# Attention stage of a hybrid layer: 64-row halves, a two-batch stagger, and the split of q and k on GpSimd

**Profile.** How to read it: one execution, slowest core, us unless ns; L and a number is a source line. 1 busy time by engine, 2 the same in 40 slices (tenths; PEclk the granted TensorE clock), 3 DMA queues, 4 the chain that set the end, 5 groups by cost and what they waited for, 6 DMA issues and landing times. The chain is left out here.

```text
span 621.6 us, 10785 instructions
## 1 busy us (share of the span) xinstructions
PE 517.1 (83%) x4132; PEld 294.9 (47%) x4132; DVE 311.6 (50%) x793; ACT 273.6 (44%) x470; POOL 155.1 (25%) x152
## 2 busy tenths in 40 slices
PE   4988998886599999991568898997987599999991
PEld 3754565533455656540244545545432255656551
DVE  4556778865352222215759686866823343222222
ACT  1756464631231751220156856666666232752110
POOL 6662558574105320005200000000000105320005
PEclk9989999998599999996679998998999899999997
DMA  6005232320492221002000000000000002231004
GB/s 228 1 23 158 85 128 72 131 93 13 181 410 107 86 78 51 18 26 69 0 2 1 1 1 1 2 0 1 1 1 1 1 1 78 89 98 43 25 27 135
DMA packets 24566, 38.32 MB, mean 62 GB/s; under 512 B 4544, under 2 KB 20672, under 8 KB 23488
## 3 DMA queue, kind: packets, MB, share of 16 engines
q1 hardware_dynamic: 22976, 33.38, 15.6%
q0 software_dynamic: 1536, 4.20, 2.1%
HBM read 25.63 MB, written 9.83 MB: 57 GB/s over the span
## 5 line engine op out<-in xcount | busy, mean ns | idle before, releaser
L867 ACT ACTIVATE att_probs<-att_sT 128x512 f32<-128x512 f32 x96 | 56.2, 598 | 34.9 <-PE att_sT L943 28.3
L457 PE MATMUL ffn_pd<-down_sb,ffn_hT 128*128 128x256 f32 x256 | 61.3, 382 | 2.8 <-ACT ffn_hT L401 2.7
L442 PE MATMUL ffn_gu<-gate_up_sb,ffn_xgT 128*128 128x512 f32 x128 | 58.3, 598 | 0.0
L442 PE MATMUL ffn_gu<-gate_up_sb,ffn_xnT 128*128 128x512 f32 x128 | 57.8, 594 | 0.0
L396 ACT ACTIVATE ffn_sg<-ffn_gu 128x512 f32<-128x512 f32 x36 | 21.7, 602 | 73.1 <-PE ffn_gu L442 61.1
L457 PEld LDWEIGHTS ffn_pd<-down_sb,ffn_hT 128*128 128x128 f32 x256 | 46.4, 190 | 13.9 <-issue 5.3
L252 DVE COPY ffn_xgT<-ffn_px 128x256 f32<-128x256 f32 x20 | 8.5, 425 | 77.5 <-PE ffn_px L531 77.5
L401 ACT ACTIVATE ffn_hT<-ffn_pt 128x512 f32<-128x512 f32 x36 | 21.5, 598 | 57.7 <-PE ffn_pt L554 57.7
L258 DVE TENSOR_TENSOR ffn_h<-ffn_sg,ffn_gu 128x512 f32<-128x512 f32 x36 | 24.7, 685 | 43.9 <-ACT ffn_sg L396 43.9
L780 DVE TENSOR_REDUCE att_top<-att_pf 128x2 f32<-128x512 f32 x64 | 40.5, 683 | 7.3 <-PE att_pf L928 6.9
L225 POOL DMA_INDIRECT ffn_yback<-slots_y,ffn_slot x16 | 15.5, 971 | 111.1 <-DMA slots_y<-ffn_yout 106.8
(11 more groups left out here) (292 smaller groups left out, 1035.3 us busy)
## 6 DMA issues: line engine op xcount, KB each, us to landing
gate_up_sb<-gate_up SPq DMA_DIRECT2D x6, 1024.0 KB, 4.9
down_sb<-down SPq DMA_DIRECT2D x1, 4096.0 KB, 20.9
gate_up_sb<-gate_up SPq DMA_DIRECT2D x1, 3072.0 KB, 11.0
ffn_xg<-slots_x SPq DMA_DIRECT2D x20, 128.0 KB, 2.0
slots_y<-ffn_yout SPq DMA_DIRECT2D x20, 128.0 KB, 1.7
slots_x<-zeros SPq DMA_DIRECT2D x1, 2176.0 KB, 8.8
gate_up_sb<-ssd_xdt SPq DMA_DIRECT2D x128, 16.0 KB, 1.8
ffn_rest_x<-slots_x SPq DMA_DIRECT2D x14, 128.0 KB, 2.2
```

Source lines behind the costliest of these rows:

```text
L442: mm = pe.matmul(gu[u][:, cols], lhsT(k), W["gate_up"][:, e, k, cols], start=(k == 0), stop=(k == KD - 1))
L457: mm = pe.matmul(pd[:, 0:D], hT[u][:, k, :], W["down"][:, e, k, :], start=(k == 0), stop=(k == KF - 1))
L867: act.activation(probs[g % PB][:, :], sT[g % SB][:, :], ACT.Exp).then_inc(probs_ready, 1)
```

**Old kernel.**

| | us |
|---|---|
| median of 3 runs | 621.68 |
| the profiled execution | 623.39 |
| its span in the profile | 621.6 |
| granted TensorE clock over the span | 0.944 |
| PE / DVE / ACT / POOL busy | 517.1 / 311.6 / 273.6 / 155.1 |
| attention: first normalise to the next stage's first instruction | 293.8 to 491.6 |
| attention: first and last exponential | 327.6 and 484.3 |

**Reference program.**

```python
q, k = _apply_rope(q, cos, sin), _apply_rope(k, cos, sin)
k, v = jnp.repeat(k, rep, axis=1), jnp.repeat(v, rep, axis=1)
scores = jnp.einsum('bhtd,bhsd->bhts', q, k) / math.sqrt(HD)
scores = scores + mask[None, None, :, :]
attn = jax.nn.softmax(scores, axis=-1)
y = jnp.einsum('bhts,bhsd->bhtd', attn, v)
x = x + y.transpose(0, 2, 1, 3).reshape(B, T, D) @ wo.T
```

**Modification.** Two heads' scores are computed as two matmuls of 64 rows each, one on the upper and one on the lower half of TensorE's rows, into two banks; k is no longer held with zeros, and the causal mask is added in 64-row pieces. The row maxima reach the transposed q by a transpose of their own and six DMAs per tile, in place of the second transpose and copy of q. The rotation and split of q and k, and the copy of V, move to GpSimd for all tiles but the first; ScalarE copies the projection out of PSUM for it. Buffers of q and k are doubled, and fronts start up to two batches ahead. Scores have four PSUM banks; o, yT and wo join the front in a ring of three. The weighing of V lags three slots in place of one, and its stationary operand is 9 columns wide, not 32. The core of the diff:

```diff
-        SB, FB, LAG, QUAD = 2, 4, 1, 4
-        PB = 2 * QUAD - 1
+        SB, FB, LAG, QUAD = 4, 3, 3, 4
+        PB = 8
...
-        qs = sb("qs", [P, TS, H, ROWS], BF16)
-        ks = sb("ks", [P, TS, HKV, ROWS], BF16)
-        qTa = sb("qTa", [P, G * REP, L], BF16)
-        qTb = [sb(f"qTb{i}", [P, G, REP, L], BF16) for i in range(2)]
-        kz = [sb(f"kz{i}", [P, G, HALF, L], BF16) for i in range(2)]
-        V = [sb(f"V{i}", [P, TS, HKV, 32]) for i in range(3)]
+        raw = sb("raw", [P, QKV])
+        qs = [sb(f"qs{i}", [P, TS, H, ROWS], BF16) for i in range(2)]
+        ks = [sb(f"ks{i}", [P, TS, HKV, ROWS], BF16) for i in range(2)]
+        qT = [sb(f"qT{i}", [P, G * REP, L], BF16) for i in range(2)]
+        max_parts = sb("max_parts", [P, 3, HALF, G * REP], BF16)
+        max_rows = sb("max_rows", [3 * H, TS, P], BF16)
+        kT = [sb(f"kT{i}", [P, G, L], BF16) for i in range(2)]
+        V = [sb(f"V{i}", [P, TS, HKV, HD + 1]) for i in range(3)]
...
-        SLOTS = range(-1, B * NU + LAG + 4)
...
+        SLOTS = range(-5, B * NU + LAG + 12)
...
+        def pairs_at(first, step, count):
+            return [first + int(step * (m // 2)) for m in range(count)]
...
-            ("xnT", 0, "act", [-1], [5], [-2], [-3]),
-            ("xnT", 1, "act", [-1], [5], [0], [-2]),
-            ("qkv", 0, "dve", [-1], [6], [-1], [-1]),
-            ("qkv", 1, "dve", [-1], [8], [4], [1]),
-            ("kT", 0, "act", [-1], [8], [1], [1]),
-            ("qTa", 0, "act", [-1, -1], [8, 9], [3, 3], [2, 2]),
-            ("kT", 1, "act", [-1], [13], [6], [5]),
-            ("qTa", 1, "act", [-1, -1], [11, 12], [6, 7], [5, 5]),
-            ("max0", 0, "dve", [-1] * 8, two_to_a_slot(13, 8),
-             [4, 5, 5, 6, 6, 7, 7, 8],
-             [2, 3, 3, 4, 4, 5, 5, 6]),
-            ("qTb", 0, "act", [-1, -1], [19, 19], [10, 12], [11, 13]),
-            ("max1", 1, "dve", two_to_a_slot(-1, 16), two_to_a_slot(18, 16),
-             [8, 9, 9, 10, 11, 11, 12, 13, 13, 14, 15, 15, 16, 16, 16, 17],
-             [7, 8, 8, 9, 10, 10, 11, 12, 12, 13, 14, 14, 15, 16, 16, 17]),
-            ("qTb", 1, "act", [7, 7], [26, 26], [21, 22], [20, 20]),
+            ("xnT", 0, "act", [-5], [-5], [-13]),
+            ("xnT", 1, "act", [-5], [-5], [-9]),
+            ("qkv", 0, "act", [-5], [-4], [-11]),
+            ("qkv", 1, "act", [-5], [-4], [-5]),
+            ("kT", 0, "act", [-4], [4], [-1]),
+            ("qTa", 0, "act", [-4, -4], [4, 5], [-1, 0]),
+            ("max0", 0, "dve", pairs_at(-3, 0, 8), pairs_at(6, 1, 8), pairs_at(2, 2, 8)),
+            ("kT", 1, "act", [-3], [6], [4]),
+            ("qTa", 1, "act", [-3, -3], [6, 7], [9, 10]),
+            ("rows", 0, "act", [-2], [19], [11]),
+            ("max1", 1, "dve", pairs_at(-1, 1, 16), pairs_at(13, 1.5, 16), pairs_at(13, 1.5, 16)),
+            ("rows", 1, "act", [6], [26], [26]),
         ]
-        SEQ = [(kind, nb, t, m, who, g + (max(nb, 1) - 1) * NU)
-               for nb in range(B) for kind, t, who, *slots in FRONT for m, g in enumerate(slots[min(nb, 3)])]
+        SEQ = [(kind, nb, t, m, "dve" if (kind, nb, t) == ("qkv", 0, 0) else who, g + (max(nb, 1) - 1) * NU)
+               for nb in range(B) for kind, t, who, *slots in FRONT for m, g in enumerate(slots[min(nb, 2)])]
+        for e, q in ENDS.items():
+            tile = (q // (2 * TS), q // 2 % TS)
+            SEQ.append(("o", *tile, q % 2, "dve", e + 3))
+            if q % 2:
+                SEQ.append(("yT", *tile, 0, "dve", e + 5))
+                SEQ.append(("wo", *tile, 0, "dve", e + 11))
...
-        NORM_AT = {-1: [1], **{(b - 1) * NU - 3: [b] for b in range(2, B)}}
...
+        NORM_AT = {-5: [1], **{(b - 2) * NU + 4: [b] for b in range(2, B)}}
...
+        @block.sync
+        def _(sp):
+            for b in range(B):
+                for t in range(TS):
+                    sp.wait_ge(*take_no(place("rows", b, t, 0)))
+                    for r in range(3 * HALF):
+                        row = ROWS * (r % HALF) + TYPES * HD + r // HALF
+                        sp.dma_start(qT[b % 2][row:row + 1, :, t * P:(t + 1) * P],
+                                     max_rows[G * REP * r:G * REP * (r + 1), t, :]).then_inc(max_rows_placed[t], 16)
+        def rotate(eng, own, done, src, t):
...
+            eng.tensor_tensor(ropeA[:, :], src[:, 0:QK], cosT, ALU.mult).then_inc(done, own.step())
+            eng.tensor_tensor(rb[:, :, 0], qk[:, :, 1], sn[:, :, 0], ALU.mult).then_inc(done, own.step())
+            eng.tensor_tensor(rb[:, :, 1], qk[:, :, 0], sn[:, :, 1], ALU.mult).then_inc(done, own.step())
+        def split(eng, own, done, b, t):
...
+            eng.tensor_copy(parts[:, 0, :], ropeA[:, :]).then_inc(done, own.step())
...
+            eng.tensor_tensor(ropeB[:, :], ropeA[:, :], parts[:, 0, :], ALU.subtract).then_inc(done, own.step())
...
+            eng.tensor_copy(parts[:, 1, :], ropeB[:, :]).then_inc(done, own.step())
...
+            eng.tensor_tensor(parts[:, 2, :], ropeB[:, :], parts[:, 1, :], ALU.subtract).then_inc(parts_ready, 1)
...
+            if b >= 1:
+                q1 = parts[:, 0, 0:H * HD].rearrange("p (h d) -> p h d", d=HD).unsqueeze(2).broadcast_to([P, H, 3, HD])
+                eng.tensor_copy(q[:, :, 0:3 * HD].rearrange("p h (r d) -> p h r d", d=HD), q1).then_inc(done, own.step())
+            q2 = parts[:, 1, 0:H * HD].rearrange("p (h d) -> p h d", d=HD).unsqueeze(2).broadcast_to([P, H, 2, HD])
+            eng.tensor_copy(q[:, :, 3 * HD:5 * HD].rearrange("p h (r d) -> p h r d", d=HD), q2).then_inc(done, own.step())
+            eng.tensor_copy(q[:, :, 5 * HD:6 * HD], parts[:, 2, 0:H * HD].rearrange("p (h d) -> p h d", d=HD)).then_inc(done, own.step())
+            kp = parts[:, :, H * HD:QK].rearrange("p r (h d) -> p h r d", d=HD)
+            eng.tensor_copy(k[:, :, 0:3 * HD].rearrange("p h (r d) -> p h r d", d=HD), kp).then_inc(done, own.step())
+            eng.tensor_copy(k[:, :, 3 * HD:5 * HD].rearrange("p h (r d) -> p h r d", d=HD), kp[:, :, 0:2, :]).then_inc(done, own.step())
+            eng.wait_ge(done, own.n)
+            eng.tensor_copy(k[:, :, 5 * HD:6 * HD], kp[:, :, 0, :]).then_inc(rows_ready, 1)
...
+                for t in range(TS):
+                    if (b, t) == (0, 0):
+                        continue
+                    pool.wait_ge(*take_no(place("qkv", b, t, 0)))
+                    pool.wait_ge(parts_ready, TS * b + t)
+                    if b >= 3:
+                        pool.wait_ge(pv_done, (b - 2) * NU)
+                    pool.tensor_copy(V[b % 3][:, t, :, 0:HD], raw[:, QK:QKV].rearrange("p (h d) -> p h d", d=HD)).then_inc(split_step, own.step())
+                    rotate(pool, own, split_step, raw, t)
+                    pool.wait_ge(split_step, own.n)
+                    pool.tensor_tensor(ropeA[:, :], ropeA[:, :], ropeB[:, :], ALU.add).then_inc(raw_used, 1)
+                    pool.wait_ge(raw_used, TS * b + t)
+                    split(pool, own, split_step, b, t)
...
+                    rotate(dve, own, dve_done, src, t)
                     dve.wait_ge(dve_done, own.n)
                     dve.tensor_copy(V[b % 3][:, t, :, 0:HD], src[:, QK:QKV].rearrange("p (h d) -> p h d", d=HD)).then_inc(tk, 1)
                     dve.tensor_tensor(ropeA[:, :], ropeA[:, :], ropeB[:, :], ALU.add).then_inc(dve_done, own.step())
...
+                    split(dve, own, dve_done, b, t)
+                if kind == "o":
+                    pot = src[:, :].rearrange("p (i k r) -> p i k r", i=REP, k=4)
+                    q = 2 * TS * b + 2 * t + m
...
+                if kind == "yT":
+                    if TS * b + t >= 1:
+                        dve.wait_ge(*in_no(place("wo", *divmod(TS * b + t - 1, TS), 0)))
+                    dve.tensor_copy(yT[:, :, :], src[:, 0:KD * P].rearrange("p (k n) -> p k n", k=KD)).then_inc(tk, 1)
+                if kind == "wo":
+                    dve.tensor_tensor(x[:, TS * b + t, :], x[:, TS * b + t, :], src[:, 0:D], ALU.add).then_inc(tk, 1)
+                if kind == "max0":
+                    pairs = top[:, 0, :].rearrange("p (w h) -> p w h", h=HALF)[:, 4 * (m // 2):4 * (m // 2) + 4, m % 2]
+                    dve.tensor_reduce(pairs, src[:, :].rearrange("p (w s) -> p w s", w=4), AX.X, ALU.max).then_inc(tk, 1)
+                if kind == "max1":
+                    pairs = top[:, 1, :].rearrange("p (w h) -> p w h", h=HALF)[:, 2 * (m // 2):2 * (m // 2) + 2, m % 2]
+                    dve.tensor_reduce(pairs, src[:, :].rearrange("p (w s) -> p w s", w=2), AX.X, ALU.max).then_inc(tk, 1)
...
+                if kind == "qkv":
+                    if TS * b + t >= 2:
+                        act.wait_ge(raw_used, TS * b + t - 1)
+                    act.activation(raw[:, :], src[:, 0:QKV], ACT.Copy).then_inc(tk, 1)
                 if kind == "kT":
...
-                    kT = src[:, 0:G * P // 2].bitcast(BF16).rearrange("p (g n) -> p g n", g=G)
```

(135 more changed lines are left out.)

208 lines of the change are left out of this document (67 added, 141 removed).

**Effect.** Change in run time: -3.5%.

The changed kernel takes 601.06 us (600.15 to 602.79, four runs) beside 621.34 us for the kernel before in the same rounds: a ratio of 0.9648, 95% interval 0.9607 to 0.9688. It is 20.3 us faster; 45 us were forecast.

A forecast was written before the change was run, and what follows sets the result against it. TensorE was taken to bound the attention; after the change, 3 x 31 + 19 = 112 us in place of 156.7 saves 45 us, with the 34 us start unchanged, giving 577 us, range 558 to 603.

The forecast's parts named there:

- 31 us for each of batches 0, 1 and 2 and 19 for batch 3: Attention, first to last exponential: 3 x 31 + 19 = 112 us in place of 156.7, a saving of 45 us.
- the 34 us ahead of the first exponential: Start of the attention: left unchanged at 34 us, GpSimd's first tile and the maxima's DMAs set against shorter passes.
- no engine needs over 26 us a batch: Attention batches: TensorE 25 us, ScalarE about 25.5, VectorE about 23.5, GpSimd 18; the ring made this 31 us.
- 44 to 45 us for each of three batches before: Attention before the change: the time of each of three batches that 31 us was to replace.
- the 156.7 us from the first to the last exponential: Attention before the change: the measured stretch that was to become 112 us.
- the ring as a brake: Attention batches: in-order work through three banks will not fill 26 us, so 31 us; 603 us if it stalls TensorE.
- set the DMAs off against the shorter passes: Ahead of the first exponential: GpSimd's first tile and the maxima's DMAs against shorter passes, leaving 34 us unchanged.
- TensorE bounds the attention: Attention before the change: TensorE busy 38.8 of 44 us over a middle batch, 24.1 of 30 in the last.
- the 25.5 and 23.5 us a batch: Attention batches: ScalarE's work after fewer copies, about 25.5 us, and VectorE's without rotating and splitting, about 23.5 us.
- TensorE's 25 us: Attention batches: TensorE's work a batch if paired 64-row matmuls run at once and q's second transposes go.
- The way to a slower kernel: GpSimd's copies and subtractions at about 24 us a tile, seven tiles 168 us, kernel about 633 us; slower: 0.05.

**Why the size was wrong and the direction right.**

**What decided the outcome.** The later batches gained what was forecast and the start and batch 0 lost it again. Batches 1, 2 and 3 took 44.5, 41.6 and 26.0 us and now take 32.8, 28.0 and 18.8: 32.5 us less. The stretch from the first normalise to the end of batch 0 took 78.4 us and now takes 86.3: 7.9 us more. That leaves 24.6 us; the whole stage went from 197.8 to 173.4 us between the two profiled executions (623.39 and 600.15 us), and the kernel from 621.34 to 601.06 us by the medians of the timed runs, where 577 us had been forecast. The main cause of the shortfall that a run shows is the ring of three PSUM banks in the start and batch 0: a fourth bank for it, taken from the scores, brought the kernel to 590.07 us.

**The step that failed** is a term of the sum: 31 us for each of batches 0, 1 and 2 and 19 for batch 3, with the 34 us ahead of the first exponential left as they were. Batch 0 and the start do not fit it. They took 47.2 and 39.1 us, together 21.3 us over; the other three batches came to 79.6 us where 81 had been put, in part because batch 1 was 1.8 us over and batch 2 3.0 under. The 31 us came from "no engine needs over 26 us a batch", which failed for TensorE: it was busy 38.9 us in batch 0 and 29.8 in batch 1. Batch 0 is no middle batch: the maxima of its own second tile, batch 1's transposes of k and q and its maxima, and batch 2's transposes and projection are done in it, TensorE's granted clock is 0.82, and its first eight blocks alone took 22.3 us. (The forecast also read 44 to 45 us for each of three batches before; the third had 41.6. Its sum is unharmed, as it went by the 156.7 us from the first to the last exponential.)

**What stood in its place.** The largest part shown is the ring. The change fills the maxima by pairs of banks out of a ring cut from four banks to three, and TensorE and VectorE then take turns: 1.85 us a pair where two reductions need 1.29, at a granted clock of 0.50. With four banks in the ring and three for scores, nothing else changed, the kernel took 590.07 us against 601.06 (ratios to the kernel before 0.945 and 0.965); the start and batch 0 took 37.3 and 40.3 us, 8.7 of the 21.3 us back. The forecast had named the ring as a brake and sized it by one allowance for all batches; the fourth bank gave back only 1.7 us in the other three batches together, against those 8.7 where maxima follow each other without pause.

A second part is the way of the maxima into q. The forecast set the DMAs off against the shorter passes. The first score started 4.95 us behind the end of the copy that the DMAs read, and TensorE waited 5.7 us for them in two places of the start and batch 0; with two DMAs of three rows in place of six of one it waited 3.1 us, but in the longest run, the one profiled, the start still took 39.0 us, and the kernel's 597.15 us are not clear of the noise. A third, argued from the trace and not tried, is VectorE beside GpSimd, told below: the two operations shown there lose 0.9 us ahead of the first score. Two other explanations were tried and did not carry by themselves. With matmuls added so that TensorE's clock in the first eight blocks was 0.84 and not 0.69, they still took 21.8 us; at 0.85, with the ring of four, they took 18.0. And with batch 1's front moved later, the start fell to 33.5 us, batch 0 grew, and the time stayed at 602.54 us.

With the ring of four, 12 to 13 us of the 21.3 remain. Batch 0 has 9.3 of them: TensorE was busy 35.4 of its 40.3 us, and 22.1 of the last 22.3, so most of that is TensorE's own work, at a granted clock of 0.89. The start has 3.3, and TensorE still waited 6.1 us there and in batch 0 for the DMAs of the maxima. What the clock, the DMAs and the order of pieces cost each was not tried apart.

**The engine that bounds.** "TensorE bounds the attention" was half the truth. With the score matmuls of the last three batches and the maxima of the last two run twice, the kernel took 610.17 us; TensorE was busy 5.1 and 5.4 us longer in batches 1 and 2, which took 4.3 and 4.5 us more, so TensorE does bear on the pace. But with the rotation and split of two of the four batches put back on VectorE, the kernel took 622.53 us and had no gain left: four tiles of 4.5 us, 18 us of VectorE work, cost 21.7 us in batches 0 and 1. While VectorE splits, it empties no bank: in one split TensorE waited 2.81 us and ScalarE had no scores for 5.70 us. TensorE's clock fell with these waits, from 0.82 to 0.72 in batch 0 and from 1.00 to 0.88 in batch 1, and its same matmuls took 6.3 and 4.2 us longer; how much of the 21.7 us is the clock was not tried. So, in this order of pieces, the move of the split to GpSimd is the largest single part of the gain that a run shows. What two halves at once are worth no run shows: with the halves issued in turn they still ran at once, and the time stayed at 602.91 us.

**What came out as forecast.** The work of ScalarE and VectorE, which did not exceed the 25.5 and 23.5 us a batch put on them in batches 1 to 3 (21.7 and 22.4 in batch 1, 18.8 and 20.0 in batch 2). TensorE's 25 us fit batch 2 alone (25.2) of the middle batches. GpSimd took 8.5 us a tile (9 estimated). A pair of 64-row scores ran in 0.39 us, where a single score of 128 rows had taken 0.386. The way to a slower kernel, GpSimd at 24 us a tile, did not come about; no run shows that figure. The time, 601.06 us, lies near the far edge of the range (558 to 603), which had been set for a ring that stalls TensorE: the forecast had the right suspect there, but no size worked out for it, so that the range held is in part luck.

**What to carry to other kernels.**

Price the first round of a pipeline by itself: what the steady rounds prefetch, it does in the open, and here it took 47 us where its followers took 28 to 33. Count a ring's banks against the size of its pieces: with pieces of two banks, producer and consumer took turns in a ring of three, and a fourth bank took the kernel from 601.06 to 590.07 us. When engines work in order behind a shared ring, work moved to an idle engine can be worth more than its busy time (18 us of work cost 21.7 us here, in part through the clock), since other engines stop while a bank is not emptied.

**What the runs showed of the hardware.**

Small operations of VectorE on SBUF were slower while GpSimd worked. In the changed kernel's timeline, first with GpSimd's rotation running beside them (start, duration, engine, line):

```profile
323.84 0.30 DVE L852 TENSOR_SCALAR att_max_parts<-att_top 128x32 bf16<-128x32 f32 x1
324.00 0.86 POOL L722 TENSOR_TENSOR att_ropeA<-att_raw,for_att_sb 128x320 f32<-128x320 f32 x1
324.17 0.74 DVE L854 SCALAR_TENSOR_TENSOR att_rest<-att_top,att_max_parts 128x32 f32<-128x32 f32 x1
324.82 0.60 POOL L723 TENSOR_TENSOR att_ropeB<-att_raw,for_att_sb 128x160 f32<-128x160 f32 x1
324.95 0.57 DVE L856 CAST att_max_parts<-att_rest 128x32 bf16<-128x32 f32 x1
...
348.43 0.19 DVE L854 SCALAR_TENSOR_TENSOR att_rest<-att_top,att_max_parts 128x32 f32<-128x32 f32 x1
348.65 0.24 DVE L856 CAST att_max_parts<-att_rest 128x32 bf16<-128x32 f32 x1
```

and from 348 us with GpSimd idle: 0.74 us against 0.19, 0.57 against 0.24. Reductions out of PSUM kept their 0.686 us throughout. The Trainium skill's page "SBUF — State Buffer", section "SBUF: two separate sides", has VectorE and GpSimd share one pair of ports under an exclusive lock, which an operation of VectorE with two SBUF inputs or in a two-port mode needs, so that the loser waits out a whole instruction; the trace agrees, as VectorE's 0.74 us, with two SBUF inputs, end at 324.91 us, just behind GpSimd's 0.86 us at 324.86.

Two 64-row matmuls of 512 columns ran in 0.39 to 0.40 us, also when other matmuls of the upper rows stood between them in the program: the lower half's score then started with the upper half's, ahead of two upper masks. The Trainium skill's page "TensorE: Matmul & The Clock Gate", section "Part 3: Packing small matmuls — row/col tiling", has matmuls in different row groups run at once, which the trace bears out; it also has matmuls start strictly in program order, and there the trace shows otherwise, so the measurement decides here.
